# Edge messages of a graph layer: selection masks from key distances on ScalarE

## What was changed

DVE still finds the low ten bits of the node numbers (`key_row`, now one buffer for each picked tile), after batches 1, 4 and 6 of an iteration (before: after batches 2, 5 and 7). The comparisons are gone from DVE. ACT computes for each of the eight key ranges the distance |key - constant| of 128 x 128 elements, four ranges after each of batches 7, 0, 2, 3, 5 and 6, and after batches 0, 3 and 6 the mask as ReLU(1 - distance) over 128 x 1024 elements. The constant of 128 x 1024 int16 becomes one of 128 x 8 f32.

```diff
--- before.py
+++ after.py
@@ -146,13 +146,14 @@
         x_high = sb("x_high", [P, LOWS, highs, ROW], BF16)
         x_mid = sb("x_mid", [P, LOWS, highs, ROW], BF16)
         x_low = sb("x_low", [P, LOWS, highs, ROW], BF16)
-        key_const = sb("key_const", [P, LOWS, P], I16)
+        minus_key = sb("minus_key", [P, LOWS])
+        key_distance = sb("key_distance", [P, LOWS, P], BF16)
         high_const = sb("high_const", [P, highs], I32)
         pick_nodes = sb("pick_nodes", [P, picks], I32)
         pick_high = sb("pick_high", [P, picks], I32)
         is_high = sb("is_high", [P, picks, highs], BF16)
         node_slot = [sb(f"node_slot{j}", [P, P], I16) for j in range(PICKS)]
-        key_row = sb("key_row", [P, P], I16)
+        key_row = [sb(f"key_row{j}", [P, P], I16) for j in range(PICKS)]
         masks = [sb(f"masks{j}", [P, LOWS, P], BF16) for j in range(PICKS)]
         picked_terms = sb("picked_terms", [P, ROW, highs])
 
@@ -197,6 +198,7 @@
         highs_found = sem("highs_found")
         nodes_in = [sem(f"nodes_in{j}") for j in range(PICKS)]
         keys_found = sem("keys_found")
+        key_distances_done = sem("key_distances_done")
         masks_built = sem("masks_built")
         selected = sem("selected")
         picked = sem("picked")
@@ -310,7 +312,7 @@
                 sp.dma_start(to, what).then_inc(consts_in, 16)
             load_edges(0, 0)
             sp.dma_start(x_rest, x_table).then_inc(table_in, 16)
-            for to, what in ((key_const[:, :, :].rearrange("p a e -> p (a e)"), key_consts),
+            for to, what in ((minus_key[:, :], key_consts),
                              (high_const[:, :], high_consts), (pick_nodes[:, :], pick_src)):
                 sp.dma_start(to, what).then_inc(picks_in, 16)
 
@@ -575,6 +577,40 @@
                 act.activation(onehot[u % 2][:, :], dist[:, :], ACT.Relu,
                                bias=one_col[:, 0:1], scale=-1.0).then_inc(onehot_ready, 1)
 
+            def key_distances(k, j, lows):
+
+                act.wait_ge(keys_found, k)
+                for low in lows:
+                    op = act.activation(key_distance[:, low, :], key_row[j][:, :], ACT.Abs,
+                                        bias=minus_key[:, low:low + 1])
+                op.then_inc(key_distances_done, 1)
+
+            def build_masks(k, j):
+
+                act.wait_ge(key_distances_done, 2 * k)
+                act.activation(masks[j][:, :, :], key_distance[:, :, :], ACT.Relu, bias=one_col[:, 0:1],
+                               scale=-1.0).then_inc(masks_built, 1)
+
+            def masks_after(i, u, first, last):
+                if first and u == 0:
+                    act.wait_ge(picks_in, 16 * 3)
+                    key_distances(1, 0, range(0, LOWS // 2))
+                if u == 7:
+                    key_distances(PICKS * i + 4, 0, range(0, LOWS // 2))
+                if u == 0 and not last:
+                    key_distances(PICKS * i + 1, 0, range(LOWS // 2, LOWS))
+                    build_masks(PICKS * i + 1, 0)
+                if u == 2 and not last:
+                    key_distances(PICKS * i + 2, 1, range(0, LOWS // 2))
+                if u == 3 and not last:
+                    key_distances(PICKS * i + 2, 1, range(LOWS // 2, LOWS))
+                    build_masks(PICKS * i + 2, 1)
+                if u == 5 and not last:
+                    key_distances(PICKS * i + 3, 2, range(0, LOWS // 2))
+                if u == 6:
+                    key_distances(PICKS * i + 3, 2, range(LOWS // 2, LOWS))
+                    build_masks(PICKS * i + 3, 2)
+
             def edges(slow):
                 def step(i, first, last):
                     for u in range(batches(last)):
@@ -590,6 +626,7 @@
                         if first and u == 0:
                             act.wait_ge(table_split, 2)
                             act.activation(table(x_mid), x_rest, ACT.Copy).then_inc(table_split, 1)
+                        masks_after(i, u, first, last)
 
                 iterations(act, step)
 
@@ -762,23 +799,12 @@
                 dve.tensor_tensor(to, x_rest, piece[:, :, :, :].rearrange("p a h c -> p (a h c)"),
                                   ALU.subtract).then_inc(table_split, 1)
 
-            def first_masks(i, k, j):
+            def find_keys(i, k, j):
 
                 dve.wait_ge(nodes_in[j], 16 * i + 16)
-                at_least(dve, masks_built, k - 1)
-                dve.tensor_scalar(key_row[:, :], node_slot[j][:, :], KEYS - 1, None,
+                at_least(dve, masks_built, k - PICKS)
+                dve.tensor_scalar(key_row[j][:, :], node_slot[j][:, :], KEYS - 1, None,
                                   ALU.bitwise_and).then_inc(keys_found, 1)
-                dve.wait_ge(keys_found, k)
-                mask_half(j, 0)
-
-            def mask_half(j, half):
-                lows = slice(half * LOWS // 2, (half + 1) * LOWS // 2)
-                return dve.tensor_tensor(masks[j][:, lows, :],
-                                         key_row[:, :].unsqueeze(1).broadcast_to([P, LOWS // 2, P]),
-                                         key_const[:, lows, :], ALU.is_equal)
-
-            def last_masks(j):
-                mask_half(j, 1).then_inc(masks_built, 1)
 
             def multiply_pick(k):
 
@@ -812,19 +838,13 @@
             def picks_after(i, u, first, last):
                 if first and u == 0:
                     subtract_piece(x_mid, x_low[:, :, :, :].rearrange("p a h c -> p (a h c)"), 3)
-                    first_masks(0, 1, 0)
-                if u == 0 and not last:
-                    last_masks(0)
-                if u == 2 and not last:
-                    first_masks(i, PICKS * i + 2, 1)
-                if u == 3 and not last:
-                    last_masks(1)
-                if u == 5 and not last:
-                    first_masks(i, PICKS * i + 3, 2)
+                    find_keys(0, 1, 0)
+                if u == 1 and not last:
+                    find_keys(i, PICKS * i + 2, 1)
+                if u == 4 and not last:
+                    find_keys(i, PICKS * i + 3, 2)
                 if u == 6:
-                    last_masks(2)
-                if u == 7:
-                    first_masks(i + 1, PICKS * i + 4, 0)
+                    find_keys(i + 1, PICKS * i + 4, 0)
 
             def find_highs():
                 dve.wait_ge(picks_in, 16 * 3)
@@ -1034,8 +1054,7 @@
         "b2": np.tile(b2, (2, 1)),
         "self_in_w": self_in_w,
         "consts": constants(),
-        "key_consts": np.tile((np.arange(LOWS)[None, :, None] * P + np.arange(P)[:, None, None]).astype(np.int16),
-                              (1, 1, P)).reshape(P, -1),
+        "key_consts": -(np.arange(LOWS)[None, :] * P + np.arange(P)[:, None]).astype(np.float32),
         "high_consts": np.tile(np.arange(highs, dtype=np.int32), (P, 1)),
     }
```

## The program it belongs to

```python
h = relu(edge_feat @ W1 + b1)                  # per edge, 32 -> 64
w_000, w_011, w_101, w_110 = split((h @ W2 + b2).reshape(e, 4, 8, 8))
s_e, v_e = s[src], v[src]                      # the rows of the source nodes
m0 = ALPHA * (einsum(s_e * sh0, w_000) + C110 * einsum(v_e, sh1, w_110))
m1 = ALPHA * (einsum(s_e, sh1, w_011) + einsum(v_e * sh0, w_101))
out = segment_sum(m0, m1 by dst) + self_interaction(s, v)
x = layernorm(x + out)
```

## The kernel as it stood

| | before |
|---|---|
| time, median of 3 runs (lowest to highest) | 3668.43 us (3667.53 to 3669.06) |
| profiled execution, its time / its span | 3666.69 us / 3664.9 us |
| PE busy (matmul) | 3337.5 us, 91% |
| DVE busy | 3300.7 us, 90% |
| ACT busy | 2173.6 us, 59% |
| POOL busy | 2698.4 us, 74% |
| mean granted TensorE clock | 0.996 |
| chain that ended last | PE 56%, DVE 21%, issue 15%, DVE's sequencer 7% |
| DVE comparisons for masks (L776), in a stretch of 150 us | 25 of 425 ns |

### One profiled run, no edit

One profiled execution on the slowest core, in us unless ns is written; L12 is line 12 of the kernel. 1 busy time (PEld: TensorE's weight loads), 2 busy tenths in 40 slices (PEclk: granted clock), 3 DMA queues, 4 the chain that ended last, 5 costly groups with the idle time before them and its releaser, 6 DMA issues.

```text
span 3664.9 us, 99635 instructions
## 1 busy us (share of the span) xinstructions
PE 3337.5 (91%) x25837; PEld 1690.2 (46%) x25837; DVE 3300.7 (90%) x8557; ACT 2173.6 (59%) x8626; POOL 2698.4 (74%) x2838
## 2 busy tenths in 40 slices
PE   5999999999999999999999999999999999999997
PEld 2444444444444444444444444444444444444443
DVE  7989998989999999999999999999999999999997
ACT  4656555656565656556556565655656565656565
POOL 7777777777777777777777777777777777777772
PEclk9999999999999999999999999999999999999999
DMA  4111111111111111111111111111111111111111
GB/s 114 32 32 32 32 32 32 32 33 32 32 32 32 32 33 32 32 32 32 32 32 30 32 32 32 32 32 32 32 32 32 32 32 32 32 32 32 32 32 35
DMA packets 222632, 125.39 MB, mean 34 GB/s; under 512 B 147743, under 2 KB 196852, under 8 KB 222196
## 3 DMA queue, kind: packets, MB, share of 16 engines
q0 software_dynamic: 90688, 46.61, 9.5%
q1 hardware_dynamic: 131924, 78.55, 8.3%
HBM read 123.32 MB, written 1.60 MB: 34 GB/s over the span
## 4 chain that ended last, share of the span: by engine, by line
PE 56%; DVE 21%; issue 15%; DVEq 7%; DMA 0%; SPq 0%; ACT 0%; ACTq 0%
PE pick_ps L447 28%; PE hid_ps L408 8%; DVE win_sum L848 7%; PE w_ps L423 7%; PE win_ps L434 6%; DVEq L854 5%; PE win_ps L464 4%; DVE v_sh L718 3%; DVE prod L734 3%; PE w_ps L417 3%; DVE prod L744 2%; DVE rows L796 2%; DVE sum_s L751 1%; DVE prod_s L723 1%; DVE picked_terms L787 1%
## 5 line engine op out<-in xcount | busy, mean ns | idle before, releaser
L390 POOL DMA_INDIRECT rows<-x_rows_dram,src_slot x2834 | 2698.2, 952 | 910.6 <-issue 847.4
L560 ACT ACTIVATE inputs<-rows,sh_slot 128x32 f32<-128x32 f32 x3125 | 744.0, 310 | 479.9 <-DVE rows L796 475.6
L548 ACT ACTIVATE hidden<-hid_ps,b_sb 128x256 f32<-128x256 f32 x782 | 364.0, 465 | 986.8 <-PE hid_ps L408 983.3
L423 PE MATMUL w_ps<-w_sb,hidden 64*128 64x256 f32 x6250 | 804.6, 377 | 0.2
L447 PE MATMUL pick_ps<-x_high,masks 128*128 128x384 bf16 (+1 forms) x2328 | 774.8, 333 | 1.2
L447 PE MATMUL pick_ps<-x_mid,masks 128*128 128x384 bf16 (+1 forms) x2328 | 766.9, 329 | 0.0
L447 PE MATMUL pick_ps<-x_low,masks 128*128 128x384 bf16 (+1 forms) x2328 | 766.9, 329 | 0.0
L734 DVE TENSOR_TENSOR prod<-w_ps,inputs 128x768 f32<-128x768 f32 x782 | 740.0, 946 | 0.0
L567 ACT ACTIVATE dist<-cst,dst_sb 128x32 f32<-128x32 f32 x3125 | 739.2, 310 | 0.0
L434 PE MATMUL win_ps<-prod,onehot 128*32 128x360 f32 x6250 | 637.3, 479 | 10.3 <-DVE prod L754 6.6
L423 PEld LDWEIGHTS w_ps<-w_sb,hidden 64*128 64x128 f32 x6250 | 603.0, 189 | 61.5 <-ACT hidden L548 1.0
(11 more groups left out here) (68 smaller groups left out, 2446.6 us busy)
## 6 DMA issues: line engine op xcount, KB each, us to landing
feat_slot<-feat_dram SPq DMA_DIRECT2D x196, 256.0 KB
rows<-x_rows_dram,src_slot POOLq DMA_INDIRECT x2834, 2.4
node_slot<-pick_keys_dram SPq DMA_DIRECT2D x292, 32.0 KB
sh_slot<-sh_dram SPq DMA_DIRECT2D x196, 32.0 KB
src_slot<-src_dram SPq DMA_DIRECT2D x196, 8.0 KB
y_sb<-x_table_dram SPq DMA_DIRECT2D x1, 1664.0 KB, 11.1
dst_sb<-dst_dram SPq DMA_DIRECT2D x1, 1568.0 KB, 6.7
first_sb<-dst_first_dram SPq DMA_DIRECT2D x1, 1568.0 KB, 10.5
```

The lines of the kernel that those rows point to most:

```text
L390: pool.indirect_dma_start(out=rows[:, u, t, :], out_offset=None, in_=x_rows, in_offset=bass.IndirectOffsetOnAxis(ap=src_slot[u // LOAD][:, ...
L423: mm = pe.matmul(w_ps[u % 2][:, t, :], hidden[u % 2][at:at + HALF, t % 2, :], w2_sb[at:at + HALF, :], start=False, stop=t % 2 == 1 or t == ...
L560: op = act.activation(inputs[u % 2][:, t, 0:ROW], rows[:, u, t, :], ACT.Copy, scale=sh_slot[u // LOAD][:, u % LOAD, t, 0:1])
```

## A guess before measuring

The prediction took the edge loop, its chain passing between PE and DVE, to bound the kernel. A net 0.07 us in some 97 iterations, about 7 us, plus perhaps 1 or 2 at the start, gave 3,659 us, range 3,635 to 3,690.

## Timing with the edit

The edit saved 0.57% of the run time.

| | before | after |
|---|---|---|
| time, median | 3668.1 us | 3646.78 us (3646.47 to 3648.56) |
| ratio, after to before | | 0.9943, interval 0.9925 to 0.996 |
| profiled execution's span | 3664.9 us | 3644.9 us |
| DVE busy | 3300.7 us, 90% | 3090.2 us, 85% |
| ACT busy | 2173.6 us, 59% | 3173.5 us, 87% |

What follows compares the result with a forecast made beforehand.

Steps and rivals of the forecast that it cites:

- PE and DVE share the chain, and most comparisons stand where DVE waits for PE anyway: Edge loop, about 37 us for eight batches: the chain of waits passes between PE and DVE; most comparisons leaving DVE overlap its waits.
- Only the half mask after batch 2 is on the chain: After batch 2, the only comparison leaving DVE that is on the chain; from key_row to v_sh are 0.57 us.
- The gain there is capped by PE's wait of 0.27 us: After batch 2: PE waited only 0.27 us for the window sum that follows, which limits the gain from removing the comparison.
- key_row after batch 4 costs its own 0.20 us: Moved key_row lands just ahead of the sum, where the chain runs through DVE alone, adding about 0.20 us.
- The net is 0.07 us in an iteration, about 7 us: Whole loop: gain less the cost of the moved key_row, 0.07 us in each of some 97 iterations, about 7 us.
- Perhaps 1 or 2 us more from a start without the large constant: Start of the kernel: no large constant there, perhaps saving another 1 or 2 us.
- ACT gets 10.9 us more in an iteration and has room everywhere it is needed: ACT in the loop: 10.9 us on top of 21.9 busy, 33 of 36.7 us, fitting even after batch 3.
- The forecast's 0.24 us between the starts of small operations: ACT: small operations start every 0.24 us; with 0.82 ns an element, four distances of 128 take about 1.26 us.
- the tightest place: ACT after batch 3: next ReLU of hidden starts near 2014.7, ends near 2015.2, PE takes it at 2015.72; it just fits.
- The strongest way to the other side, hidden values coming late by ACT: ACT int16-input operations or their ReLU cost 0.3 us more per tile; each iteration grows 0.3 us, about 3,690 us.

## Afterwards

### Why the prediction was right, and what was mis-sized

The main cause of the gain is the place of one comparison. DVE builds the masks by six half comparisons in an iteration, and key_row is the short DVE instruction that finds the key bits for them. With only the half mask after batch 2 left out of the kernel before, the time fell from 3666.95 to 3632.7 us; with the five others left out and this one kept it did not fall (3671.13 us). The change made the kernel faster by 21 us because it took that comparison off the chain, worth 34 us, and it gave 13.5 us back by putting a key_row on the chain after batch 4.

- *PE and DVE share the chain, and most comparisons stand where DVE waits for PE anyway.* Right. DVE's busy time fell by 210 us, and its wait for the picks ahead of the multiply rose from 147.8 to 265.3 us.
- *Only the half mask after batch 2 is on the chain.* Right, by the two runs above. A kernel that kept every mask on DVE and did just this half one batch earlier took 3645.19 us, as fast as the change: relieving DVE was not needed for this gain.
- *The gain there is capped by PE's wait of 0.27 us.* The right mechanism, the size too small. From the start of its weight matmuls in batch 3 to the start of the window's turn (the matmuls that take DVE's window sum) PE needed 1.30 us before and 0.96 after, a gain of 0.34 us. That it is a cap shows in two kernels: DVE's first product of batch 3 came 0.59 us sooner in the changed kernel and 0.35 us sooner with the half mask alone left out, both in the mean and counted from DVE's accumulation after batch 2, and yet the stretch of batches 1 to 3 fell by about as much in both, 0.34 and 0.36 us. The stated wait is counted from the modelled end of the matmuls ahead of it, and the turn can start before that end: after the change the weights start at 2001.62 with 1.03 us of length, yet the turn starts at 2002.58. The wait to use is the distance of two starts, less the same distance where nothing is waited for.
- *key_row after batch 4 costs its own 0.20 us.* The right place, the size too large. DVE started the next instruction 0.12 us after it, and the distance of its neighbours grew by 0.13 us; the stretch of batches 4 to 6 grew by 0.10 us. With this key_row found one batch earlier, where DVE waits for PE, the changed kernel took 3633.27 us, 13.5 us less. The Trainium skill (Perfetto Trace Analysis, "Optimizing Scalar/DVE Operations") says that the profiled length of a DVE or ScalarE instruction holds a write acknowledgement that overlaps with the next instruction; the trace agrees, with 0.20 us of length and 0.12 us to the next start.
- *The net is 0.07 us in an iteration, about 7 us.* This is the step that failed: the gain was put too small and the cost too large, and both errors made the net too small. Measured, it is 0.34 less 0.10, that is 0.24 us in an iteration, and times 97 some 23 us. The forecast of 3,659 us was therefore 12 us too high; the sign and the range held.
- *Perhaps 1 or 2 us more from a start without the large constant.* This did not come. The first multiply of picked terms started 2.8 us later than before, at 67.03 and not at 64.26 us; that is why the time fell by 21 us while the loop gave 23. It started at 66.64 us in the changed kernel with the key_row moved, and between 65.35 and 65.95 in the four other kernels that leave the masks used by PE on DVE, so a later start goes with the masks on ACT, by an amount that single traces do not fix.
- *ACT gets 10.9 us more in an iteration and has room everywhere it is needed.* Right in the loop. Its operations took 388 and 1148 ns in the mean and four distances 1.27 us (1.26 in the forecast), so 24 distances and three ReLUs come to 7.6 + 3.4 = 11.0 us. The forecast's 0.24 us between the starts of small operations is not in the rows it named, which have lengths: the trace has 0.21 us for 32 elements and 0.29 for 128. At the tightest place the next ReLU of hidden values ran from 2004.58 to 2005.03, and PE took its result at 2005.36. With the same work added to ACT in the kernel before, the time stayed (3666.84 us, ratio 0.9997). The Trainium skill (ScalarE: Activation LUTs, "Rules for kernel authors") gives about 0.3 us for an activation and 0.83 ns for an element, an estimate of 0.41 and 1.15 us here; the trace has 0.388 and 1.148.
- *The strongest way to the other side, hidden values coming late by ACT.* In the loop it did not come; in the start it did, once. PE waited for hidden values for 6.0 us in the whole run, and all of it is one wait of 6.04 us: there ACT, which takes its list in order, first waited for key_row and made the first mask, and made the hidden values behind it, at 53.83 and not at 45.85 us.

The tightest place after the change, in the timeline after, ACT and PE:

```profile
2003.53 1.15 ACT L591 ACTIVATE masks<-key_distance,one_col 128x1024 bf16<-128x1024 bf16 x1
...
2004.58 0.45 ACT L550 ACTIVATE hidden<-hid_ps,b_sb 128x256 f32<-128x256 f32 x1
...
2005.36 1.03 PE L425 MATMUL w_ps<-w_sb,hidden 64*128 64x256 f32 x8
```

ACT took the mask's ReLU at 2003.53, started the ReLU of hidden values 1.05 us later and was done 0.33 us before PE took its result.

### What to carry to other kernels

Where two engines pass the chain to and fro, the busy time that an instruction takes does not price it; its place does. One of six equal comparisons was worth 34 us here, and the other five nothing. A gain ahead of a wait of the other engine is capped by that wait, and an instruction put where one engine runs the chain alone costs the distance to its successor. Before work goes to another engine, try to move it on its own engine to a place where that engine waits; here that gave the same gain, 3645.19 us beside 3646.78. Look at the start of the kernel by itself: work that has room in the loop can still delay what stands behind it there. Take both terms of such a sum as distances between starts, since here a length of 0.20 us cost 0.12 and a stated wait of 0.27 us was worth 0.34, and a difference of two small terms can be off by more than its own size.

### What was not expected of the hardware

- ACT went from 59% to 86% busy, with 2,623 more instructions in its list, at no cost to the kernel: 3666.84 us beside 3668.4.
- A DVE instruction of 128x128 int16 that lasts 0.20 us held its successor for only 0.12 us, where the successor did not need its result. Where it did, the distance was 0.23 us: before the change key_row started at 2046.89, and the comparison that reads it at 2047.12.
- The length of key_row varies, and what it costs need not follow. After batch 4 of the changed kernel it lasted from 0.19 to 0.39 us, 0.23 in the mean, and held its successor for 0.11 us in the mean. With the comparison that reads it behind it, a longer key_row lengthened the stretch: 13.17 us and not 13.02 where five of the six comparisons were left out. What makes it longer is not shown.
